# Unread TensorE products in the waits of a two-block transformer's last tail

### Which function is being tuned?

```python
x = x + _L0_xattn_ref(_layernorm(x), ctx_512, ctx_512, q_norm_w, k_norm_w, w_out)
x = x + _L0_ffn_ref(_layernorm(x), W_router, W_gate, W_up, W_down, ..., expert_bias)
x = x + _L1_xattn_ref(_layernorm(x), ctx_512, W_k, b_k, ln_gamma, ln_beta)
x = x + _L1_ffn_ref(_layernorm(x), router_w, w_gate, w_up, w_down)

def _L1_ffn_ref(hidden_states, router_w, w_gate, w_up, w_down):
    ...
    logits = xf @ router_w.T
    topk_w, topk_idx = jax.lax.top_k(jax.nn.softmax(logits), 8)
    pos = (jnp.cumsum(onehot, axis=0) * onehot).sum(-1) - 1
    dest = jnp.where(pos < CAP, slot_expert * CAP + pos, E * CAP)
    ...  # gather the tokens of each expert
    hmid = jax.nn.silu(xb @ w_gate) * (xb @ w_up)
    yb = hmid @ w_down
    ...  # weighted, added to the tokens
```

### Which lines change?

A helper is added that issues n products of the bf16 identity by the bf16 mask, 512 columns each, into a given bank of PSUM. No engine reads these results, no semaphore is set by them, and each bank is started afresh by its next user. The helper is called in five places of TensorE's program: 6 products after the wait for the constants, 54 after the last similarity product, 14 at the start of the last list, 18 after its positions, and 22 after its last products.

```diff
+            def keep_clock(bk, n):
+
+                for _ in range(n):
+                    pe.matmul(bank(bk).rearrange("p (r k) -> p r k", k=P), identb[:, :],
+                              mask_qk[:, :].unsqueeze(1).broadcast_to([P, NT, P]), start=True, stop=True)
+
             def first_group(fb):
...
             def last_list():
                 b = B - 1
+                keep_clock(0, 14)
                 pe.wait_ge(S["pair_out"], 1 + 2 * b)
                 pe.matmul(bank(7), ident[:, :], SLOTS[:, :], start=True, stop=False, skip_group_check=True)
                 positions(b, 6)
+                keep_clock(0, 18)
                 for t in range(NT):
                     pe.wait_ge(S["high_ready"], 1 + NT * b + t + 1)
...
                     mm = pe.matmul(bank(5, 0, E1), SPREAD[:, c, :], OWN[:, c, :], start=(c == 0), stop=(c == SB - 1))
                 mm.then_inc(S["list_ps"], 1)
+                keep_clock(3, 22)
...
                 similarity(2)
                 similarity(3)
+                keep_clock(7, 54)
                 for t in range(NT):
                     pe.wait_ge(S["xn4_ready"], 1 + NT * b + t + 1)
...
             pe.wait_ge(setup_loaded, SETUP_LOADED)
+            keep_clock(7, 6)
             first_group(0)
```

### Where does the old version spend its time?

The page is one execution under the profiler, slowest core; times in us unless marked ns, Lnnn a source line. Parts: engine busy times, 40 slices in busy tenths (PEclk is TensorE's granted clock), DMA queues, the critical chain, the costliest instruction groups (busy, mean ns, idle before and its releaser), DMA issues.

```text
span 1351.7 us, 19376 instructions
## 1 busy us (share of the span) xinstructions
PE 1199.0 (89%) x6494; PEld 877.1 (65%) x6494; DVE 746.7 (55%) x1509; ACT 525.7 (39%) x1186; POOL 447.2 (33%) x506
## 2 busy tenths in 40 slices
PE   2789999888999988899999899998469999999990
PEld 2567787666777766777866677775346666666650
DVE  6866665785688678578866847563622222222220
ACT  4774222775412377442246643221223233333320
POOL 0531334321133532113443202121035655555530
PEclk9999999989999998999999899999569999999995
DMA  8012320001233000213300013624439999999847
GB/s 281 1 60 90 117 97 33 1 32 65 104 132 111 19 1 32 104 70 127 129 1 1 32 65 117 251 98 184 178 111 332 347 362 352 357 344 352 246 54 140
DMA packets 45745, 186.98 MB, mean 138 GB/s; under 512 B 6556, under 2 KB 9628, under 8 KB 31204
## 3 DMA queue, kind: packets, MB, share of 16 engines
q1 hardware_dynamic: 30804, 146.13, 28.3%
q0 software_dynamic: 14864, 39.85, 12.9%
HBM read 155.26 MB, written 34.90 MB: 141 GB/s over the span
## 4 chain that ended last, share of the span: by engine, by line
PE 71%; DVE 15%; ACT 4%; issue 3%; DMA 3%; POOL 2%; DVEq 0%; POOLq 0%; SPq 0%; ACTq 0%
PE PS L2369 13%; PE PS L1832 10%; PE PS L1834 9%; PE PS L1833 9%; PE PS L2385 4%; PE PS L1914 3%; PE PS L2389 3%; PE PS L1933 3%; DVE NM L1344 2%; PE PS L1851 2%; PE PS L2359 2%; ACT P L850 2%; DMA WRAW<-in_ffn 1%; DVE PT L1353 1%; PE PS L2202 1%
## 5 line engine op out<-in xcount | busy, mean ns | idle before, releaser
L2369 PE MATMUL PS<-WE,XGT 128*128 128x384 f32 x512 | 194.8, 504 | 1.5 <-DVE HM L1809 0.8
L850 ACT ACTIVATE P<-PS,NM 128x512 f32<-128x512 f32 (+3 forms) x256 | 132.0, 533 | 39.0 <-DVE NM L1344 38.6
L689 POOL CAST HH<-HID 128x512 fp32r<-128x512 f32 x44 | 37.2, 846 | 324.9 <-DVE HID L1697 320.6
L1832 PE MATMUL PS<-XTH,WHI 128*128 128x512 f32 x352 | 141.3, 401 | 3.4 <-DVE WLO L1640 3.4
L969 ACT ACTIVATE WHI<-WRAW 128x1280 fp32r<-128x1280 f32 x44 | 56.0, 1274 | 217.9 <-DMA WRAW<-in_ffn 217.9
L1834 PE MATMUL PS<-XTH,WLO 128*128 128x512 f32 x352 | 138.2, 393 | 0.0
L1833 PE MATMUL PS<-XTL,WHI 128*128 128x512 f32 x352 | 138.1, 392 | 0.0
L2369 PEld LDWEIGHTS PS<-WE,XGT 128*128 128x128 f32 x512 | 88.3, 192 | 57.7 <-issue 23.4
L1914 PE MATMUL PS<-ident,P 128*128 128x128 f32 x640 | 98.7, 291 | 28.2 <-ACT P L850 6.2
L1816 DVE COPY HMT<-PS 128x256 f32<-128x256 f32 x64 | 27.2, 425 | 163.7 <-PE PS L2378 163.7
L1344 DVE TENSOR_REDUCE NM<-PS 128x2 f32<-128x1024 f32 (+2 forms) x96 | 98.7, 1039 | 27.7 <-PE PS L1841 27.4
(11 more groups left out here) (312 smaller groups left out, 2702.2 us busy)
## 6 DMA issues: line engine op xcount, KB each, us to landing
WE<-in_we SPq DMA_DIRECT2D x64, 1152.0 KB, 8.0
WRAW<-in_ffn SPq DMA_DIRECT2D x44, 1060.0 KB, 4.9
acc<-HN SPq DMA_DIRECT2D x17, 256.0 KB, 6.0
XIN<-in_x SPq DMA_DIRECT2D x4, 1024.0 KB, 5.8
out<-X SPq DMA_DIRECT2D x4, 1024.0 KB, 4.2
out<-acc POOLq DMA_DIRECT2D x1, 4096.0 KB, 22.9
hx<-HN SPq DMA_DIRECT2D x3, 1152.0 KB, 4.5
CTX<-in_ctx SPq DMA_DIRECT2D x4, 256.0 KB, 2.8
```

Of the source, the lines that this page charges most:

```text
L850: act.activation(prob(t, n), PS[:, c0:c0 + (t + 1) * P], ACT.Exp, bias=NM[:, c:c + 1], accum_out=SSUM[:, c:c + 1]).then_inc(S["p_ready"], 1)
L1832: pe.matmul(dst, a[0], b_[0], start=first, stop=False, **kw)
L2369: mm = pe.matmul(bank(2 + s % 2, 0, 2 * F1), XGT[s % 2][:, k, :], WE[s][:, k * 2 * F1:(k + 1) * 2 * F1], start=(k == 0), stop=(k == KC - 1))
```

### What were the times without the change?

| what | us |
|---|---|
| runs, median (lowest, highest) | 1354.61 (1350.93, 1354.62) |
| profiled execution: its own time, its span | 1353.49, 1351.7 |
| TensorE busy, share of the span | 1199.0, 89% |
| granted clock of TensorE, mean of the span | 0.957 |
| granted clock 0.50 | from the slice 947 to 948 (mean 0.73) to the slice 1002 to 1003 (0.96) |
| products of 512 columns in a row (L1832 to L1834, 925.7 to 930.8) | one started every 0.23 |
| wait before the first one-hot products (L2120, start 979.09) | 4.84 |
| second gathered expert's transposes (L2359 x4, start 1002.61) | 0.60 |
| second expert's products in the chain (L2369 x4 and x4) | 1.55 and 1.29 |

### What did the forecast say?

The vector engine's chain was taken to order the last tail, with TensorE's steps at clock 0.50 costing about double. Savings of 9.6 us less 1.5 gave about 8 us, so 1346.5 us, range 1342 to 1353.

### What happened to the run time?

About level: a run takes 0.43% less time than it did.

| what | before | after |
|---|---|---|
| median of five runs, us (lowest, highest) | 1354.61 (1350.93, 1355.46) | 1347.44 (1346.77, 1350.23) |
| profiled execution, its own time and span, us | 1353.49, 1351.7 | 1350.23, 1348.4 |
| granted clock of TensorE, mean of the span | 0.957 | 0.970 |
| from the last two similarity products (start of the last group on `KVT`) to the second expert's first products, us | 942.27 to 1003.98: 61.71 | 945.36 to 1000.99: 55.63 |

The ratio is 0.9957, with a 95% interval of 0.9939 to 0.9974: the kernel became 7.2 us faster by the medians, and 3.5 to 8.3 us by the interval.

What follows compares the result with a forecast made beforehand.

Steps and rivals of the forecast that it cites:

- six products at the start: In a wait for setup and the first stacks: worth at most 0.5 us either way.
- logits: Last tail: products go from 6.93 to 3.5 us at full clock, going by twelve records in 1.47, 3.4 saved.
- HN's transposes: Last tail, after TensorE's 14.19 us wait: 3.67 to about 2.2 us, as they must follow four HN tiles; 1.5 saved.
- last tile of one-hots: Last tail, the last one-hot products: 0.4 us saved at full clock.
- spread products: Last tail: 3.65 to 1.9 us at full clock, 1.8 saved.
- gathered transposes: Last tail: 1.12 to 0.6 us at full clock, 0.5 saved.
- first expert: Its eight products, at the end of the tail: 4.90 to 2.9 us at full clock, 2.0 saved.
- That the clock sets these steps' price: Last tail: at clock 0.50 every TensorE step costs about double; full clock saves 9.6 us in sum.
- That the clock stays up, less 1.5 us for a sag among the thin one-hot products: Last tail: longest idle left about 2 us, so clock expected to stay up; 1.5 us off for sag around 980 us.
- That a shorter tail is a shorter kernel: Behind the tail the experts keep TensorE busy to the end, so what the tail saves, the end saves.
- That none of the fillers delays the chain if the clock stays up: Tail's four waits: at full clock 54 products take 12.4 of 14.19 us, 22 take 5.1 of 5.83, 18 take 4.1 of 4.84.
- The way to the other side: Tail: clock falls in short gaps, fillers at 0.46 us overrun three shorter waits by 3 to 4 us; chance of slower 0.07.

### Why was the prediction right in the mechanism, and mis-sized in the clock's falls?

The kernel became faster from 1354.61 to 1347.44 us, and the main cause is that four groups of unread 512-column products hold TensorE's granted clock at 1.00 (2.4 GHz) through most of the last sequence's tail, the chain of short steps behind the last feed-forward products, where it lay at 0.50 (1.2 GHz) from about 948 to 1002 us before. With these four groups alone, the six products at the start left out, the kernel took 1347.57 us against 1354.08 of the kernel before, measured beside it; with small products of 16 columns in their places it took 1352.89 us, at a clock of 0.50 and with every step as long as before.

The prediction summed the steps of the tail at the upper clock. Step by step, in us saved; the last column is a kernel without the six at the start that also fills the gaps left (65 products in the long wait, and 4 behind each of the four one-hot tiles). HN are the last sequence's normalised rows, from which the logits are made.

| step | predicted | changed kernel's trace | gaps filled too |
|---|---|---|---|
| HN's transposes | 1.5 | 0.2 (3.67 to 3.46) | 1.6 (to 2.03) |
| logits | 3.4 | 3.2 (6.93 to 3.68) | 3.2 |
| last tile of one-hots | 0.4 | 0.0 (1.04, 1.04) | 0.4 (to 0.64) |
| spread products | 1.8 | 0.0 (3.65, 3.65) | 1.7 (to 1.97) |
| gathered transposes | 0.5 | 0.5 (1.12 to 0.66) | 0.5 |
| first expert | 2.0 | 2.1 (4.90 to 2.82) | 2.1 |
| sum | 9.6 | 6.0 | 9.5 |

- *That the clock sets these steps' price* was right: where the clock was held throughout, the predicted 9.6 us came as 9.46 from the last similarity products to the second expert (61.71 to 52.25 us). In that kernel's total, 1346.66 us, they do not show in full: it is 7.4 us below the kernel before.
- *The logits at 3.5 us, by the row of twelve transposes in 1.47 us*: that row makes 3.9 us for their 32 records, and a saving of 3.0 and not 3.4. They took 3.68.
- *That the clock stays up, less 1.5 us for a sag among the thin one-hot products*: this term was mis-sized. In the changed kernel's trace the falls took 3.6 of the 9.6 us. The sag at the one-hot products came, and the spread products and the last one-hots gained nothing. A fall that was not forecast came at the end of the idle time in front of HN's transposes. The prediction took a longest idle time of "about 2 us" to be harmless; it was 2.53, as the 54 products took 11.82 us and not the 12.4 forecast. It is harmless in some executions: with the same 54 products and 2.52 us of idle, the transposes took 2.03 us in the profile without the six products at the start.
- *That a shorter tail is a shorter kernel* was right in the traces: from the second expert's first products to the end it is 347.7 us before (1351.7 less 1003.98) and 347.4 after (1348.4 less 1000.99), and from 347.6 to 347.7 in the profiles of the five other kernels.
- *That none of the fillers delays the chain if the clock stays up*: in the changed kernel's trace none did, though the last 22 began at 0.50. The gathered transposes began 5.70 us behind the end of the spread products (995.57 less 989.87), against 5.83 before (996.02 less 990.19). In the kernel without the six at the start, the same 22 took 6.50 us instead of 6.04, and the transposes began after 6.12 us (992.04 less 985.92), so about 0.3 us were lost there.
- *The way to the other side, fillers at half clock that run over their waits by 3 to 4 us each, and a time near 1360 us*, did not come: with the two late fillers alone, which began at a clock of 0.50, the 18 products took 6.22 us in a wait of 4.84, which the tiles behind won back, and the 22 took 6.17 in 5.82. That kernel was still 0.22% faster than before (ratio 0.9978, 0.9962 to 0.9995). The clock rose while the fillers ran (0.50 from 972 to 976 us, 0.95 from 976 to 978), so that they ran over by 1.4 us and not by 3 to 4.
- *The six products at the start, at most 0.5 us either way*: 1347.44 us with them and 1347.57 without. They won nothing that can be measured. In the one profile with them, the first pair of score products took 1.20 us, against 0.71 before and 0.73 without them; whether they caused that, or it is a draw of that execution, stays open.

The predicted time, 1346.5 us, is 0.9 us below the measured one, and that closeness is in part luck. In the two profiles that have the same four groups, the tail became 6.1 and 7.2 us shorter (61.71 to 55.63 and to 54.53), by where the clock fell, and the forecast was 9.6 less 1.5, so 8.1. The medians differ by 7.2 us, and the interval of 3.5 to 8.3 us holds all of these; what the other executions' tails gained was not profiled.

The Trainium skill, on the page "TensorE: Matmul & The Clock Gate", section "What's actually happening", says that the clock's monitor looks at activity in a window that runs freely and does not start with the kernel. The traces fit this as far as they go: HN's transposes behind the same 54 products took 3.46, 3.49 and 2.03 us after idle times of 2.53, 2.52 and 2.52 us in three profiles. What set the level in each, no run shows.

### What carries over to other kernels?

Where a chain of short steps alternates between TensorE and another engine, read the granted clock of that stretch before anything else: the steps' price at the upper level is in the same trace, at another place where the same shape runs. Here 108 full-width products into free banks, sized to end just before the wait does, bought most of that price, and 480 products of 16 columns in the same places, with idle time left among them, bought none of it. Cover the short gaps too, or count the steps behind them at the lower level, and settle a gain below one per cent with many runs, as one profile shows one draw of the clock's falls.

### What did the runs show of the hardware?

- A busy TensorE is not one at the upper clock: in the kernel before, it was busy 10.00 of 10.00 us from 960 to 970 us with transposes, 64-column products and, from 968.61 us on, 512-column ones, and the clock stayed 0.50. In the profile with the two late fillers alone, the clock rose under the same transposes: 0.50 from 960 to 962 us, and 0.86 on the mean from 962 to 964.
- That rise came within HN's transposes, with 14.18 us of idle before them and nothing but these transposes on TensorE from 959.67 us until then: the clock was 0.50 up to 962.4 us and 1.00 from 962.6. The Trainium skill ("TensorE: Matmul & The Clock Gate", section "Part 4: PE-mode transpose") says that the full clock does not engage for its transpose mode. In the kernel before, the clock did stay at 0.50 through these transposes; in this profile it rose under them, so the sentence does not hold for this execution.
- The spread between executions goes with the clock: of 23 runs of the kernel before on one chip, the four with a mean clock of 0.952 took 1358.5 to 1359.0 us, and the seven with 0.958 or 0.959 took 1350.8 to 1353.0. Where the falls lay in these executions was not profiled.
- The clock falls outside the tail too. In the kernel before it was 0.50 or 0.51 on the mean from 292 to 299 us, 316 to 319.5, 524.3 to 531, 548.2 to 551.6, 756.4 to 763 and 780.4 to 783.5, with TensorE busy for 27.0 of these 30.3 us. The profile of the changed kernel has such stretches as well, 3 to 4 us later. The change does not touch them, and no run shows what filling them would give.
- At the start, the records give a granted clock of 1.00, while the durations read like those of the lower level: the first pair of score products took 0.71 us in the kernel before and 1.20 in the changed one, and the pair of 128-column mask products behind it 0.29 and 0.44. In the kernel without the six products at the start, the same mask pair took 0.44 us at 30.86 us, where the record gives 0.50. There the durations are the better guide to the level.
